# A GNN and mixture-of-experts kernel: chunk finishing on two PSUM bank pairs, tokens on the third, and x added to the residual by accumulating GpSimd transfers

**Profiler page.** How to read it: one execution, slowest core, us unless ns; L and a number is a source line. 1 busy time by engine, 2 the same in 40 slices (tenths; PEclk the granted TensorE clock), 3 DMA queues, 4 the chain that set the end, 5 groups by cost and what they waited for, 6 DMA issues and landing times.

```text
span 3455.8 us, 45564 instructions
## 1 busy us (share of the span) xinstructions
PE 2891.3 (84%) x15304; PEld 2558.8 (74%) x15305; DVE 1982.3 (57%) x3664; ACT 1332.9 (39%) x2412; POOL 1465.2 (42%) x939
## 2 busy tenths in 40 slices
PE   4542850899865699985999999999999999999798
PEld 3332630687755599985998899889988998999677
DVE  8677430656687666657454555555555555455557
ACT  0222310343333233335444444444444444444355
POOL 6888888888886477778883000000000000000000
PEclk9755975999977799997999999999999999999799
DMA  9999972988745454428554433333333343333110
GB/s 324 339 279 285 361 201 13 260 181 159 176 66 109 139 150 133 114 45 252 124 130 109 132 130 127 127 121 129 127 124 125 128 134 121 125 124 107 45 37 26
DMA packets 401011, 512.78 MB, mean 148 GB/s; under 512 B 130235, under 2 KB 312925, under 8 KB 400576
## 3 DMA queue, kind: packets, MB, share of 16 engines
q1 hardware_dynamic: 276876, 484.49, 42.7%
q0 software_dynamic: 119168, 18.55, 9.4%
q10 hardware_dynamic: 4788, 7.41, 0.6%
HBM read 373.30 MB, written 137.05 MB: 148 GB/s over the span
## 4 chain that ended last, share of the span: by engine, by line
PE 50%; POOL 16%; issue 11%; DMA 10%; DVE 9%; SPq 4%; ACT 1%; POOLq 0%; DVEq 0%; ACTq 0%
PE bank L753 46%; POOL plane_w L617 9%; DMA plane_a<-pair,slot 5%; POOL plane_a L617 5%; SPq L418 2%; DMA plane_w<-pair,slot 2%; POOL xT L647 2%; DMA gring_lo<-plane_a 1%; PE bank L767 1%; DVE gring_lo L1621 1%; PE bank L939 1%; POOL chosen L652 1%; DVE ring_lo L1932 0%; SPq L409 0%; DVE conv L1667 0%
## 5 line engine op out<-in xcount | busy, mean ns | idle before, releaser
L617 POOL DMA_INDIRECT plane_a<-pair,slot x392 | 691.4, 1764 | 145.4 <-issue 131.7
L617 POOL DMA_INDIRECT plane_w<-pair,slot x392 | 642.3, 1638 | 119.4 <-issue 109.7
L753 PE MATMUL bank<-ring_hi,h_hi 128*128 128x448 f32 x1694 | 630.5, 372 | 47.2 <-DVE ring_lo L1932 41.8
L1278 ACT ACTIVATE ring_hi<-ring_lo 128x448 fp32r<-128x448 f32 x875 | 496.9, 576 | 371.9 <-PE bank L753 353.7
L1932 DVE TENSOR_TENSOR ring_lo<-ring_lo,ring_hi 128x448 fp32r<-128x448 f32 x847 | 508.4, 622 | 210.2 <-ACT ring_hi L1278 207.2
L753 PE MATMUL bank<-ring_lo,h_hi 128*128 128x448 f32 x1694 | 621.3, 367 | 0.0
L753 PE MATMUL bank<-ring_hi,h_lo 128*128 128x448 f32 x1694 | 621.2, 367 | 0.0
L674 POOL DMA_DIRECT2D v_lo<-gru_v x4 | 3.0, 756 | 1071.8 <-PE bank L753 1071.8
L753 PE MATMUL bank<-gring_hi,hs_hi 128*128 128x512 f32 (+2 forms) x700 | 275.5, 394 | 193.2 <-DVE gring_lo L1621 188.0
L1621 DVE TENSOR_TENSOR gring_lo<-gring_lo,gring_hi 128x512 fp32r<-128x512 f32 (+2 forms) x350 | 212.2, 632 | 304.4 <-ACT gring_hi L1150 302.7
L753 PEld LDWEIGHTS bank<-ring_hi,h_hi 128*128 128x128 f32 x1694 | 320.1, 189 | 74.6 <-DVE h_lo L2002 39.0
(11 more groups left out here) (393 smaller groups left out, 5460.8 us busy)
## 6 DMA issues: line engine op xcount, KB each, us to landing
ring_lo<-plane_w SPq DMA_DIRECT2D x140, 1120.0 KB, 5.5
gring_lo<-plane_a SPq DMA_DIRECT2D x120, 512.0 KB, 4.6
plane_w<-front SPq DMA_DIRECT2D x100, 400.0 KB, 10.0
plane_a<-nat SPq DMA_DIRECT2D x75, 448.0 KB, 13.0
w_split<-nat SPq DMA_DIRECT2D x64, 512.0 KB, 4.6
w_hl<-w_split SPq DMA_DIRECT2D x16, 2048.0 KB
ring_lo<-plane_w SPq DMA_DIRECT2D x35, 896.0 KB
xT<-in_L_ffn_W SPq DMA_DIRECT2D x32, 512.0 KB, 6.8
```

Of the source, the lines that this page charges most:

```text
L617: g_.indirect_dma_start(out=plane, out_offset=bass.IndirectOffsetOnAxis(slot[:, t:t + 1], 0), in_=pair[:, k, t:t + 1], in_offset=None, com ...
L753: last = mm(ps, lhs[x], rhs[y], start=start and n == 0, stop=stop and n == 2)
L1278: A(ring_hi[:, t % HS, :], ring_lo[:, t, :].bitcast(FP32), ACT.Copy).then_inc(hi_rdy, 1)
```

**Timings so far.**

- median of 3 runs: 3454.64 us (3454.46, 3454.64, 3462.18)
- profiled execution, its own time: 3457.46 us
- span in the profile: 3455.8 us
- TensorE matmul busy: 2891.3 us, 84%
- VectorE busy: 1982.3 us, 57%
- GpSimd busy: 1465.2 us, 42%
- ScalarE busy: 1332.9 us, 39%
- scatters into plane_w, first and last start: 852.4 and 1847.6 us
- share of the chain of waits: TensorE, GpSimd, VectorE, DMA: 50%, 16%, 9%, 10%

**Reference program.**

```python
# block 1: xn = layernorm(x); for each of 2 layers:
h_res = h
h = segment_sum(norm[:, None] * (h @ W)[row], col) + (dis * dis)[:, None] * (h @ W) + b
h = safe(relu(layernorm(safe(h), g, be))) + h_res
x = x + h
# block 2: xt = layernorm(x); logits = xt @ Wr + br; top 2 of 8 experts
x = x + (weights[:, :, None] * sel).sum(axis=1)   # sel: experts' outputs of layernorm(xt)
# block 3: 5 GRU layers with another segment_sum
h = gru_cell(segment_sum((h @ weight[i])[src] * edge_attr[:, None], dst), h)
# block 4: a second expert block and a layer norm
```

**Patch.** The last parts of layer 1 come in another order and on other bank pairs; the projection keeps banks 2 and 3, tokens and logits use banks 4 and 5. The tokens of a chunk are made in the time of later chunks (the second argument of `earlier_due` is the source tile within the chunk at work, the third how many chunks back), `conv` alternates between two buffers, and the scale and shift of the layer norm are folded into two VectorE passes per tile. The input x is no longer loaded into `nat` and added by VectorE: GpSimd issues eight transfers that accumulate x into `res`, those of chunks 0 to 5 ahead of the first scatter into `plane_w`, the two of chunk 6 after 24 scatters. `WS1` goes from 130 to 138 and `WSM` from 240 to 250.

```diff
-WS1, WSM = 130, 240
+WX, WS1, WSM = 24, 138, 250
 SEGMENTS = [...
-            (12, 0, 16, 1), (11, 20, NT, 2), (7, 20, NT, 0), (8, 20, NT, 2), (9, 20, NT, 0), (12, 16, NT, 1), (10, 20, NT, 2), (13, 0, NT, 0)]
+            (11, 20, 23, 2), (7, 20, 23, 1), (8, 20, 23, 0), (11, 23, NT, 2), (7, 23, NT, 1), (8, 23, NT, 0),
+            (9, 20, NT, 1), (10, 20, NT, 0), (12, 0, NT, 1), (13, 0, NT, 0)]
...
-def earlier_due(n, t):
+def earlier_due(n, t, back):
     q = chunk_due(n, t)
-    return FINAL[ORD[q] - 1] if q is not None and ORD[q] > GCH else None
+    return FINAL[ORD[q] - back] if q is not None and ORD[q] >= GCH + back else None
...
+        def turned_ps(j):
+            return bank[4 + j // 2][:, j % 2 * D:(j % 2 + 1) * D]
... SyncE
-                    if FROM[p - RP] < DONE[GCH - 1] <= FROM[p - RP + 1]:
-                        sp.dma_start(nat[:, 0:NT - 1, :], x_tiles).then_inc(x_in, 16)
-                        sp.dma_start(nat[0:LAST, NT - 1, :], a["x"][(NT - 1) * 128:N, :]).then_inc(x_in, 16)
... GpSimd, behind the last scatter into plane_a
+            def add_x(c):
+                pool.wait_ge(chunk_done[0], c + 1)
+                t0, t1 = GOFF[c] // 128, min((GOFF[c] + GWID[c]) // 128, NT - 1)
+                g_.dma_start(res[:, t0:t1, :], x_tiles[:, t0:t1, :], accum_op=ALU.add).then_inc(x_added, 16)
+                if t1 == NT - 1:
+                    g_.dma_start(res[0:LAST, NT - 1, :], a["x"][(NT - 1) * 128:N, :], accum_op=ALU.add).then_inc(x_added, 16)
+
+            for c in range(GCH - 1):
+                add_x(c)
             for n in range(WS1):
+                if n == WX:
+                    add_x(GCH - 1)
                 scatter_w(n)
... TensorE: project and turn_chunk
-                    if ORD[q] >= GCH + 2:
-                        pe.wait_ge(lg_taken, ORD[q] - GCH - 1)
...
-                pe.wait_ge(conv_taken, min(ORD[q] + 2, 2 * GCH))
+                wait_taken(pe, LAST_OF[FIN2[0]])
...
-                due = earlier_due(n, 12)
+                due = earlier_due(n, 6, 3)
+                if due is not None:
+                    logits(due)
+                due = earlier_due(n, 12, 2)
                 if due is not None:
                     turn_chunk(due)
-                due = earlier_due(n, 18)
-                if due is not None:
-                    logits(due)
... VectorE: normalize
-                    last = V.tensor_scalar(conv[:, j, :], safe[:, j, :], gmean[:, j:j + 1], grstd[:, j:j + 1], ALU.subtract, ALU.mult)
+                    last = V.scalar_tensor_tensor(conv[:, j, :], safe[:, j, :], gmean[:, j:j + 1], grow[:, l, 1, :], ALU.subtract, ALU.mult)
                 link(last)
-                link(V.tensor_tensor(conv[:, 0:tiles, :], conv[:, 0:tiles, :], grow[:, l, 1:2, :].to_broadcast([128, tiles, D]), ALU.mult))
+                for j in range(tiles):
+                    last = V.scalar_tensor_tensor(conv[:, j, :], conv[:, j, :], grstd[:, j:j + 1], grow[:, l, 2, :], ALU.mult, ALU.add)
+                link(last)
... VectorE: add_to_res and what was add_input
-                link(V.tensor_tensor(conv[:, 0:tiles, :], conv[:, 0:tiles, :], grow[:, l, 2:3, :].to_broadcast([128, tiles, D]), ALU.add))
-                last = V.scalar_tensor_tensor(res[:, t0:t0 + tiles, :], conv[:, 0:tiles, :], 0.0, res[:, t0:t0 + tiles, :], ALU.max, ALU.add)
-                link(last)
-
-            def add_input(q):
+                if q == FIN2[0]:
+                    v.wait_ge(x_added, 16 * (GCH + 1))
+                link(V.scalar_tensor_tensor(res[:, t0:t0 + tiles, :], conv_of(q)[:, 0:tiles, :], 0.0, res[:, t0:t0 + tiles, :], ALU.max, ALU.add))
+
+            def token_stats(q):
                 t0, tiles = tiles_of(q)[1:]
-                v.wait_ge(x_in, 64)
-                whole = min(tiles, NT - 1 - t0)
-                last = V.tensor_tensor(res[:, t0:t0 + whole, :], res[:, t0:t0 + whole, :], nat[:, t0:t0 + whole, :], ALU.add)
```

More of the change, by code:

```diff
@@ L209, in build @@
         parked = sb("parked", [128, len(KEPT), KD, 512])
-        conv = sb("conv", [128, 4, D]); fin_mask = sb("fin_mask", [128, 2, D], U32); safe = sb("safe", [128, 4, D])
+        both_conv = (sb("conv", [128, 4, D]), parked[:, 0, :, :].rearrange("p k (a f) -> p (k a) f", f=D)); fin_mask = sb("fin_mask", [128, 2, D], U32); safe = sb("safe", [128, 4, D])
         hs_hi, hs_lo = (hs0_hi, hs1_hi), (hs0_lo, hs1_lo)
@@ L329, in build @@
         scope.pop().close()
-        consts = sem("consts"); zeros_set = sem("zeros_set"); dst_in = sem("dst_in"); src_in = sem("src_in"); ew_in = sem("ew_in"); x_in = sem("x_in")
+        consts = sem("consts"); zeros_set = sem("zeros_set"); dst_in = sem("dst_in"); src_in = sem("src_in"); ew_in = sem("ew_in"); x_in = sem("x_in"); x_added = sem("x_added")
         padded = sem("padded"); filled_0 = sem("filled_0"); filled_a = sem("filled_a"); filled_w = sem("filled_w"); dve_n = sem("dve_n")
@@ L776, in turn_chunk @@
                     for k in range(KD):
-                        last = tr(tile_ps(j)[:, k * 128:(k + 1) * 128], nat[:, t0 + j, k * 128:(k + 1) * 128], ident[:, :])
+                        last = tr(turned_ps(j)[:, k * 128:(k + 1) * 128], nat[:, t0 + j, k * 128:(k + 1) * 128], ident[:, :])
                     last.then_inc(tr_done, 1)
@@ L784, in logits @@
                     for k in range(KD):
-                        last = mm(bank[2][:, j * X0:(j + 1) * X0], xT[:, k, (t0 + j) * 128:(t0 + j + 1) * 128], ewr[:, k, :], start=(k == 0), stop=(k == KD - 1))
+                        last = mm(bank[4][:, j * X0:(j + 1) * X0], xT[:, k, (t0 + j) * 128:(t0 + j + 1) * 128], ewr[:, k, :], start=(k == 0), stop=(k == KD - 1))
                 last.then_inc(lg_ps, 1)
@@ L811, in _ @@
                     project(due)
-                due = earlier_due(n, 12)
+                due = earlier_due(n, 6, 3)
+                if due is not None:
+                    logits(due)
+                due = earlier_due(n, 12, 2)
                 if due is not None:
                     turn_chunk(due)
-                due = earlier_due(n, 18)
-                if due is not None:
-                    logits(due)
-            project(FINAL[-1])
-            for q in FINAL[-2:]:
+            fourth_last, third_last, before_last, last_q = FINAL[-4:]
+            project(last_q)
+            logits(fourth_last)
+            for q in (third_last, before_last, last_q):
                 turn_chunk(q)
@@ L1185, in keep_tokens @@
                     act.wait_ge(tr_done, TILES2[ORD[q] - GCH] + min(j // 2 * 2 + 2, tiles))
-                    A(xT[:, :, t * 128:(t + 1) * 128], tile_ps(j).rearrange("p (k n) -> p k n", k=KD), ACT.Copy).then_inc(tr_out, 1)
+                    A(xT[:, :, t * 128:(t + 1) * 128], turned_ps(j).rearrange("p (k n) -> p k n", k=KD), ACT.Copy).then_inc(tr_out, 1)
                     evicted[0] += 1
@@ L1200, in _ @@
                     take_sum(ENDS[n])
-                due = earlier_due(n, 3)
+                due = earlier_due(n, 1, 2)
                 if due is not None:
@@ L1206, in _ @@
                     chunk_root(due)
-                due = earlier_due(n, 15)
+                due = earlier_due(n, 14, 1)
+                if due is not None:
+                    token_roots(due)
+                due = earlier_due(n, 15, 2)
                 if due is not None:
                     keep_tokens(due)
[L1210 to L1213, removed]
+            third_last, before_last, last_q = FINAL[-3:]
             take_sum(LAST_OF[last_q])
+            normal_tokens(third_last)
+            chunk_root(last_q)
+            token_roots(before_last)
+            keep_tokens(third_last)
             normal_tokens(before_last)
-            chunk_root(last_q)
+            token_roots(last_q)
             keep_tokens(before_last)
-            token_roots(last_q)
             normal_tokens(last_q)
@@ L1637, in add_sum @@
                 last.then_inc(taken_d, 1)
+            conv_of = lambda q: both_conv[1] if q in FIN2 and FIN2.index(q) % 2 == 1 else both_conv[0]
             def take_conv(q):
                 l, t0, tiles = tiles_of(q)
+                conv = conv_of(q)
                 v.wait_ge(projd, ORD[q] + 1)
@@ L1705, in take_logits @@
                 v.wait_ge(lg_ps, ORD[q] - GCH + 1)
-                V.tensor_tensor(lg[:, t0:t0 + tiles, :], bank[2][:, 0:tiles * X0].rearrange("p (t e) -> p t e", e=X0),
+                V.tensor_tensor(lg[:, t0:t0 + tiles, :], bank[4][:, 0:tiles * X0].rearrange("p (t e) -> p t e", e=X0),
                                 ebr[:, :].rearrange("p (a e) -> p a e", a=1).to_broadcast([128, tiles, X0]), ALU.add).then_inc(lg_taken, 1)
@@ L1725, in _ @@
                     add_sum(ENDS[n])
-                due = earlier_due(n, 2)
-                if due is not None:
-                    token_scales(due)
                 due = chunk_due(n, MID + 1)
@@ L1734, in _ @@
                     keep_finite(due)
+                due = earlier_due(n, 9, 3)
```

(17 more changed lines are left out.)

**Outcome.** New time over old: 1.0120, so slower.

The changed kernel took 3496.86 us (median of 4 runs, 3495.76 to 3505.38) against 3458.38 us before (4 runs, 3454.46 to 3462.18): a ratio of 1.0120, 95% interval 1.0099 to 1.0140, so some 38 us slower. The profiled execution of the changed kernel took 3505.38 us, 8.5 us above the median, with a span of 3503.7 us; its scatters into `plane_a` ended some 10 us later than in the profile before (last start 860.2 against 850.6 us). So part of the lateness may belong to the change, which also alters the normalization of layer 0; no run tries this alone.

The account below looks back on a forecast made before the run. VectorE's routing and GpSimd's scatters meet at the first token gather, with GpSimd expected last. The sum 24 - 20 = +4 us, plus one or two where the gather queues behind scatters, led to 3460 us, range 3434 to 3476.

Parts of the forecast that it names:

- The first gather 24 us later: Ahead of the first token gather: GpSimd waits for chunk 5, starts scatters near 899, reaches gathers near 1168; expert stage 24 us later.
- the 2 us for the last adds: On GpSimd ahead of the gathers: the last adds of x take some 2 us beyond the 138 scatters' 267 us.
- Ten scatters fewer behind the experts, 20 us less: Behind the expert stage: 142 scatters instead of 152, at 2.03 us each, some 20 us less; TensorE may take a few back.
- The routing 15 to 20 us earlier: End of layer 1: cheaper finishing over two bank pairs and no x adds on VectorE bring the routing 15 to 20 us earlier.
- The way to the other side: At the first gather: shorter chunk 5 wait or faster scatters, GpSimd ready with the earlier routing, 20 us kept: about 3425 us.

**Why the prediction was wrong.**

It forecast 3460 us (3434 to 3476), most likely no change; measured were 3496.86 us. Its sum set a first gather that comes 24 us later against 20 us saved behind the experts. The first was 40 us and the second nothing: with both as measured the sum is 40 us, and the time rose by 38. The main cause of the loss is the one that it named: a GpSimd transfer that adds x into the residual waits for chunk 5 of layer 0, and it stands ahead of all of GpSimd's scatters into `plane_w`. It stood parked there for 38.3 us, the scatters began at 908.3 instead of 852.4 us, and the first token gather was issued at 1184.9 instead of 1144.9 us. With those transfers put where nothing has to be waited for, the time fell from 3496.86 to 3471.47 us; the wait alone, put into the kernel before, cost 12 us (3472.11 against 3460.09), because there 40 us of slack took the rest.

How the gather and the time go together (us; the last column is the median, the others are of the profiled execution; "no parking" is the changed kernel with the adds of chunk 5 after 28 and of chunk 6 after 38 scatters, "x earlier" has both after 28):

| kernel | first scatter into plane_w | indices ready | first gather | last gather | time |
|---|---|---|---|---|---|
| before | 852.4 | 1143.8 | 1144.9 | 1510.9 | 3458.38 |
| counts 138 and 250 alone | 850.9 | 1143.3 | 1144.4 | 1510.7 | 3460.28 |
| wait alone | 901.5 | 1148.2 | 1159.8 | 1524.4 | 3472.11 |
| changed, no parking | 863.9 | 1155.7 | 1156.8 | 1522.4 | 3471.47 |
| changed, no parking, x earlier | 865.1 | 1146.3 | 1159.8 | 1523.5 | 3468.06 |
| changed, x added by VectorE | 857.1 | 1157.5 | 1158.6 | 1524.6 | 3473.62 |
| changed, 110 scatters ahead | 905.4 | 1155.5 | 1156.6 | 1549.9 | 3498.61 |
| changed | 908.3 | 1158.4 | 1184.9 | 1547.6 | 3496.86 |

The time follows the last gather: the two differ by 1945 to 1950 us in every row (by the profiled executions' own times, 1946 to 1958). The one kernel where it does not follow the first has GpSimd full through the expert stage.

Step by step:

- **The first gather 24 us later.** Right in mechanism, too small: it was 40 us. GpSimd was forecast to start its scatters near 899 us and did at 908.3, since layer 0's chunk 5 was done 8.7 us later than in the kernel before (in the changed kernel with 110 scatters ahead of the gathers, also parked, the start was 905.4; with the wait alone in the kernel before, 901.5). Whether the change itself delays layer 0 was not tried. The 138 scatters, with the two last adds among them, took 276.6 us (908.3 to 1184.9), 2.00 us each, where 267 + 2 were forecast; the 2 us for the last adds had no row behind them, and they took 3.4 us. Beside the routing they were slower: 41 scatters in 1100 to 1184 us kept GpSimd busy and in issue gaps for 85.0 us, 2.07 us each.
- **Ten scatters fewer behind the experts, 20 us less.** This step failed outright, and it turned a clear loss into "no change". With the counts of the change alone, put into the kernel before, the last scatter started 18.6 us earlier and the time stayed (3460.28 against 3460.09 us). I had divided GpSimd's tail by its scatters and noted TensorE's 265.54 us in the same stretch of 309 us as something that "may take a few back"; it took all. The trace before already held the answer in the later part of that stretch: from 1700 to 1880 us TensorE was busy for 178.13 of 180 us, and up to 1900 us it waited 1.5 us for tiles of the plane, though the chain of waits runs through the scatters. From just ahead of the first expert step's matmuls to the first matmuls of the second GRU layer it needed 732 us before (1154.08 to 1886.11) and 733 us in the changed kernel (1190.25 to 1923.30), with a shorter tail of scatters in the second.
- **The routing 15 to 20 us earlier.** It came 14.6 us later; the sum of 3460 us did not use this step, as GpSimd was last there "whatever the routing does". VectorE's busy time did fall (52.05 and 64.94 us in 917 to 1084, from 66.62 and 72.96), but the time went into waits, 10.1 us of it for the accumulated x of chunk 6. With that wait gone the routing was ready at 1146.3 us, 2.5 us later than before, and with x added by VectorE at 1157.5, in a kernel that took 3473.62 us against 3458.60. So the new finishing order earned nothing in any run. In all five profiles that have it TensorE was busy for 38 to 42 us in 917 to 1000 us, in the three without it for 57 to 58 us. I had counted unused time of two engines as room, though they were waiting: in 850 to 1130 us of the kernel before VectorE waited 29.1 us for TensorE and 38.4 us for ScalarE, TensorE's matmuls 38.8 us for VectorE and 32.9 us for ScalarE.
- **The way to the other side**, 3425 us with GpSimd ready together with an earlier routing and the ten scatters' 20 us kept, needed both the earlier routing and the 20 us, and neither came.

That parking is the larger part is shown. The remaining 10 us or so of the changed kernel without parking are accounted for in part. Two chains were late there together: the routing, which had waited 10.7 us for x, and GpSimd, whose scatters had waited for landings behind the accumulating transfers (9.8 us in one piece). With x earlier the indices were ready only 2.5 us later than in the kernel before, but GpSimd held the first gather back by 14.9 us (its scatters had waited 12.6 us in one piece); with x added by VectorE GpSimd was ready 33.6 us ahead of the indices, and the indices came 13.7 us late. Which part of the new order keeps the routing from coming earlier was not tried.

**What to carry to other kernels.**

A wait put into an engine's queue costs everything behind it, not just the work that needs it; ask what stands behind and how much slack the queue's next meeting has (here 40 us, while the scatters began 56 us later). Work saved on one engine in a stretch is worth only what the next engine's own finish in that stretch leaves, so add up the other engine's chain to the common end before crediting it. And where two chains meet, bringing one forward shows nothing as long as the other is as late. An engine with little idle time across two stages can't be relieved by moving its work from one to the other: with 28 scatters moved from ahead of the gathers to between the expert steps, the first gather came 28 us earlier and the kernel took 3498.61 us.

**What the runs showed of the hardware.**

The scatters of GpSimd, 1.56 us each in the median, were stretched up to 4.49 us beside the routing's long VectorE passes. The timeline of the changed kernel, 1128 to 1166 us (start, us, engine):

```profile
1135.63 1.55 POOL L618 DMA_INDIRECT plane_w<-pair,slot  x1 [0.30 <-issue]
1137.06 3.49 DVE L1847 TENSOR_TENSOR xT<-row,lo_f 128x3200 bf16<-128x3200 f32 x1
1137.48 4.49 POOL L618 DMA_INDIRECT plane_w<-pair,slot  x1 [0.30 <-DMA plane_w<-pair,slot]
...
1144.80 3.49 DVE L1847 TENSOR_TENSOR xT<-row,lo_f 128x3200 bf16<-128x3200 f32 x1
1145.52 4.20 POOL L618 DMA_INDIRECT plane_w<-pair,slot  x1 [0.30 <-issue]
```

In the kernel before GpSimd was through by then and never met these passes. The same holds in each run: where GpSimd was through before the passes, no scatter into `plane_w` took over 3.34 us (four kernels), and where it met them the longest took 4.20 to 4.50 us (four kernels). The Trainium skill, "SBUF — State Buffer", section "Who interferes with whom", says that a VectorE instruction with two SBUF inputs contends with a GpSimd instruction that reads SBUF; the two rows with 4.49 and 4.20 us agree, and no run here takes the passes away.

The other surprise is the price of accumulating transfers to what follows them on GpSimd: without parking, five of them issued together near 857 us took 7.1 us to issue, and behind them one scatter waited 9.8 us in one kernel and 12.6 us in the other for the landing of an earlier scatter. That x is accumulated from GpSimd's queue at all has a reason that the Trainium skill gives ("DMA: Bandwidth & Descriptors", section "SWDGE vs HWDGE vs iDMA"): accumulation during a transfer is tied to transfers that GpSimd issues. No run here tried another queue.
